# Four moves at the head of a gated attention and FFN kernel: first weights, first rows, statistics, scores

### Which function is being tuned?

```python
def attn(x, Wqkv, bqkv, Wo, bo):              # x (4, 512, 512), Wqkv (512, 384), Wo (128, 512)
    qkv = (jnp.einsum('bsc,cf->bsf', x, Wqkv) + bqkv).reshape(B, S, 3, 128)
    q, k, v = qkv[:, :, 0], qkv[:, :, 1], qkv[:, :, 2]
    p = softmax(jnp.einsum('bqd,bkd->bqk', q, k) / sqrt(128))
    return jnp.einsum('bqd,dc->bqc', jnp.einsum('bqk,bkd->bqd', p, v), Wo) + bo

def ffn(x, gate_t, up_t, down_t, gate_s, up_s, down_s):     # gate_t, up_t (1792, 512) int32 of -1, 0, 1
    gate_out = x @ (gate_t * gate_s[:, None]).T
    up_out = x @ (up_t * up_s[:, None]).T
    return (silu(gate_out) * up_out) @ (down_t * down_s[:, None]).T

xn = layernorm(x)
out = x + attn(xn, ...) * silu(ffn(xn, ...))
```

### What was edited?

The DMA of the first 256 columns of the gate weights is issued ahead of the wait for x's second tile, and gate and up weights of these columns get a semaphore each. The first high products go by weight: both gate chunks, then both up chunks. Of the first batch's rows, ScalarE applies tiles 0 and 2 and VectorE tiles 1 and 3, and the statistics of tile 2 come after tile 1 has been applied. VectorE takes the second batch's statistics and variance behind the casts of the first q and k. The first batch's scores start with the four products of high parts, and the eight with low parts follow. The sums for the norms of wqkv and wo move from ahead of gate chunk 2 to between its gate and up products.

```diff
--- before.py
+++ after.py
@@ -153,6 +153,8 @@
 
         x_loaded = [[sem(f"x_loaded{n}_{t}") for t in range(TT)] for n in range(2)]
         xout_loaded = [sem(f"xout_loaded{t}") for t in range(TT)]
+        first_gate_loaded = sem("first_gate_loaded")
+        first_up_loaded = sem("first_up_loaded")
         gu_loaded = [sem(f"gu_loaded{k}") for k in range(WP)]
         down_loaded = sem("down_loaded")
         wqkv_loaded = [sem(f"wqkv_loaded{n}") for n in range(2)]
@@ -181,7 +183,7 @@
 
         ln_step = sem("ln_step")
         first_ln_step = [sem(f"first_ln_step{t}") for t in range(TT)]
-        first_shift_made = [sem(f"first_shift_made{t}") for t in range(HT)]
+        first_shift_made = [sem(f"first_shift_made{t}") for t in range(TT)]
         first_xn_made = [sem(f"first_xn_made{t}") for t in range(TT)]
         xn_made = sem("xn_made")
         xrows_hi_made = sem("xrows_hi_made")
@@ -286,7 +288,8 @@
 
             load_x(0)
 
-            sp.wait_ge(gu_loaded[0], 32)
+            sp.wait_ge(first_gate_loaded, 16)
+            sp.wait_ge(first_up_loaded, 16)
             for n in range(2):
                 sp.dma_start(wqkv_sb[:, bass.ts(n, HC // 2)], wqkv_rows[:, bass.ts(n, HC // 2)]).then_inc(
                     wqkv_loaded[n], 16)
@@ -348,9 +351,10 @@
                 nc.gpsimd.tensor_tensor(hid_lo[:, c, :], hidden[:, c % 2, :], hid_hi[:, c, :],
                                         ALU.subtract).then_inc(lo_made, 1)
 
+            pool.dma_start(gate_w[:, :, 0:PF], gate_rows[:, :, 0:PF]).then_inc(first_gate_loaded, 16)
             pool.wait_ge(x_loaded[0][1], 16)
-            for k in range(2):
-                load_gate_up(k)
+            pool.dma_start(up_w[:, :, 0:PF], up_rows[:, :, 0:PF]).then_inc(first_up_loaded, 16)
+            load_gate_up(1)
             for b in range(B):
                 for c in range(FC):
                     take_hidden_lo(b, c)
@@ -472,9 +476,9 @@
                 nc.scalar.activation(junk[:, bass.ts(n, half)], wqkv_flat[:, bass.ts(n, half)], ACT.Square,
                                      accum_out=square_parts[:, 3 * n:3 * n + 1]).then_inc(squares_made, 1)
 
-            for t in range(HT):
-                first_apply(t)
+            first_apply(0)
             take_first_xn_hi(0)
+            first_apply(2)
             take_first_xn_hi(1)
             act.wait_ge(gu_scale_made, 1)
             nc.scalar.activation(qkv_hi[:, 1, 0:FC], gu_scale[:], ACT.Square,
@@ -777,10 +781,9 @@
             for k in range(6):
                 first_newton(0, k)
                 first_newton(1, k)
-                if k == 2:
-                    first_stats(2)
             first_shift(0)
-            first_shift(1)
+            first_apply(1)
+            first_stats(2)
             first_stats(3)
             first_variance(2)
             first_variance(3)
@@ -792,13 +795,13 @@
             for k in range(1, 6):
                 first_newton(2, k)
                 first_newton(3, k - 1)
+            first_newton(3, 5)
+            first_shift(2)
             dve.wait_ge(scales_loaded, 32)
             nc.vector.tensor_tensor(gu_scale[:], gate_s_sb[:], up_s_sb[:], ALU.mult).then_inc(gu_scale_made, 1)
-            first_apply(2)
-            first_newton(3, 5)
+            first_apply(3)
             nc.vector.tensor_scalar(tanh_scale[:], gate_s_sb[:], 0.5 / XN_SCALE, None,
                                     ALU.mult).then_inc(scales_made, 1)
-            first_apply(3)
             take_first_xn_lo(0)
             take_first_xn_lo(1)
             dve.wait_ge(gu_norm_full, 1)
@@ -835,11 +838,11 @@
                                     -SM_SCALE / QKV_SCALE / QKV_SCALE, ALU.mult, ALU.mult)
             nc.vector.tensor_scalar(attn_scale[:], w_unscale[:, 0:1], w_unscale[:, 1:2], 1.0 / QKV_SCALE,
                                     ALU.mult, ALU.mult).then_inc(norm_step, 1)
-            layernorm_stats(1)
             gate_chunk(0, 3)
-            layernorm_variance(1)
             take_qkv_hi(0, 0)
             take_qkv_hi(0, 1)
+            layernorm_stats(1)
+            layernorm_variance(1)
             layernorm_newton(1)
             gate_chunk(0, 4)
             dve.wait_ge(norm_step, NORM_STEPS + 2)
@@ -996,6 +999,19 @@
                 if b >= 1:
                     pe.wait_ge(halfy_made, b * PC)
                     pe.wait_ge(v_read, b + 1)
+                if b == 0:
+
+                    pe.wait_ge(qkv_hi_made, 2)
+                    for t in range(TT):
+                        nc.tensor.matmul(row_bank(t), qkv_hi[:, 0, bass.ts(t, P)], qkv_hi[:, 1, :], start=True,
+                                         stop=False)
+                    pe.wait_ge(qkv_lo_made, 2)
+                    for t in range(TT):
+                        cols = bass.ts(t, P)
+                        nc.tensor.matmul(row_bank(t), qkv_lo[:, 0, cols], qkv_hi[:, 1, :], start=False, stop=False)
+                        nc.tensor.matmul(row_bank(t), qkv_hi[:, 0, cols], qkv_lo[:, 1, :], start=False,
+                                         stop=True).then_inc(scores_full, 1)
+                    return
                 pe.wait_ge(qkv_lo_made, b * 3 + 2)
                 for t in range(TT):
                     cols = bass.ts(t, P)
@@ -1031,6 +1047,14 @@
                     pe.wait_ge(o_lo_made, b + 1)
                     nc.tensor.matmul(wo_bank(t), oT_lo[:, rows], wo_hi[:], start=False, stop=True).then_inc(wo_full, 1)
 
+            def norms_of_weights():
+                pe.wait_ge(xlo_made, HC)
+                pe.wait_ge(squares_made, 4)
+                nc.tensor.matmul(NORM_BANK, ones[:], square_parts[:, 0:2], start=True, stop=False)
+                nc.tensor.matmul(NORM_BANK[:, 0:1], ones[:], square_parts[:, 3:4], start=False, stop=False)
+                nc.tensor.matmul(NORM_BANK[:, 0:1], ones[:], square_parts[:, 4:5], start=False,
+                                 stop=True).then_inc(norms_full, 1)
+
             def gate_chunk(b, c):
                 n = b * FC + c
                 if b == 0 and c % 2 == 0:
@@ -1039,6 +1063,8 @@
                     pe.wait_ge(gact_made, n - 1)
                 products(gate_bank(c), [(gate_w[:, j, bass.ts(c, P)], half[:, b % 2, j, :])
                                         for j in range(HC) for half in (xn_hi, xn_lo)]).then_inc(gate_full, 1)
+                if n == 2:
+                    norms_of_weights()
                 if n >= 2:
                     pe.wait_ge(hidden_made, n - 1)
                 products(up_bank(c), [(up_w[:, j, bass.ts(c, P)], half[:, b % 2, j, :])
@@ -1066,14 +1092,12 @@
                                                     stop=(c == FC - 1 and half is hid_lo))
                     last.then_inc(down_full, 1)
 
-            def first_chunk_hi(c, h):
+            def first_hi(bank, w, c, h):
                 cols = bass.ts(h, HS)
-                pe.wait_ge(gu_loaded[0], 32)
-                for bank, w in ((gate_bank(c), gate_w), (up_bank(c), up_w)):
-                    for j in range(HC):
-                        pe.wait_ge(xhi_made, 2 * h + j // 2 + 1)
-                        nc.tensor.matmul(bank[:, cols], w[:, j, bass.ts(c, P)], xn_hi[:, 0, j, cols],
-                                         start=(j == 0), stop=False)
+                for j in range(HC):
+                    pe.wait_ge(xhi_made, 2 * h + j // 2 + 1)
+                    nc.tensor.matmul(bank[:, cols], w[:, j, bass.ts(c, P)], xn_hi[:, 0, j, cols], start=(j == 0),
+                                     stop=False)
 
             def first_chunk_lo(c, h):
                 cols = bass.ts(h, HS)
@@ -1096,24 +1120,24 @@
             warm_up(WARM_UP[1])
             transpose_first_xn(1)
             warm_up(WARM_UP[2])
-            first_chunk_hi(0, 0)
-            first_chunk_hi(1, 0)
+            pe.wait_ge(first_gate_loaded, 16)
+            first_hi(gate_bank(0), gate_w, 0, 0)
+            first_hi(gate_bank(1), gate_w, 1, 0)
+            pe.wait_ge(first_up_loaded, 16)
+            first_hi(up_bank(0), up_w, 0, 0)
+            first_hi(up_bank(1), up_w, 1, 0)
             transpose_first_xn(2)
             transpose_first_xn(3)
             first_chunk_lo(0, 0)
             first_chunk_lo(1, 0)
-            first_chunk_hi(0, 1)
+            first_hi(gate_bank(0), gate_w, 0, 1)
+            first_hi(up_bank(0), up_w, 0, 1)
             first_chunk_lo(0, 1)
             pe.wait_ge(gu_square_made, 1)
             nc.tensor.matmul(GU_NORM_BANK, ones[:], square_parts[:, 2:3], start=True, stop=True).then_inc(gu_norm_full, 1)
-            first_chunk_hi(1, 1)
+            first_hi(gate_bank(1), gate_w, 1, 1)
+            first_hi(up_bank(1), up_w, 1, 1)
             first_chunk_lo(1, 1)
-            pe.wait_ge(xlo_made, HC)
-            pe.wait_ge(squares_made, 4)
-            nc.tensor.matmul(NORM_BANK, ones[:], square_parts[:, 0:2], start=True, stop=False)
```

(3 more changed lines are left out.)

### What does the profiler show before the change?

One profiled execution on the slowest core, in us unless ns is written; L12 is line 12 of the kernel. 1 busy time (PEld: TensorE's weight loads), 2 busy tenths in 40 slices (PEclk: granted clock), 3 DMA queues, 4 the chain that ended last, 5 costly groups with the idle time before them and its releaser, 6 DMA issues.

```text
span 371.7 us, 5454 instructions
## 1 busy us (share of the span) xinstructions
PE 364.4 (98%) x2108; PEld 191.0 (51%) x2108; DVE 217.9 (59%) x455; ACT 137.8 (37%) x241; POOL 119.7 (32%) x113
## 2 busy tenths in 40 slices
PE   8998999999999999999999999999999999999996
PEld 7843464464474444644456444464447444444445
DVE  6679877756666654367647756233256665443336
ACT  3563564325116543243312744233211654334101
POOL 4056548837101234433600134433200123433100
PEclk9999999999999999999999999999999999999999
DMA  8999875950014444000013443000001440000011
GB/s 167 291 311 140 109 119 86 174 54 1 30 71 136 98 104 131 0 3 0 5 53 121 108 99 71 2 1 2 0 30 71 136 97 9 2 0 1 2 56 56
DMA packets 54585, 27.36 MB, mean 74 GB/s; under 512 B 39328, under 2 KB 48544, under 8 KB 54560
## 3 DMA queue, kind: packets, MB, share of 16 engines
q1 hardware_dynamic: 39504, 21.51, 21.5%
q0 software_dynamic: 14624, 5.51, 13.0%
q10 hardware_dynamic: 432, 0.02, 0.1%
HBM read 20.99 MB, written 4.19 MB: 68 GB/s over the span
## 4 chain that ended last, share of the span: by engine, by line
PE 91%; DVE 5%; ACT 1%; DMA 1%; issue 1%; POOL 1%; DVEq 0%; ACTq 0%
PE psum L942 53%; PE psum L1064 26%; PE psum L959 3%; PE psum L964 1%; PE psum L1012 1%; PE psum L1030 1%; PE psum L1029 1%; PE psum L1018 1%; PE psum L1032 1%; PE psum L1013 1%; DVE hidden L731 1%; PE psum L1075 1%; DMA x_both<-in_x 1%; DVE gate_act L725 1%; PE psum L1083 1%
## 5 line engine op out<-in xcount | busy, mean ns | idle before, releaser
L348 POOL TENSOR_TENSOR hid_lo<-hidden,hid_hi 128x512 f16<-128x512 f32 x56 | 65.5, 1170 | 208.7 <-ACT hid_hi L454 208.6
L1064 PE MATMUL psum<-down_w,hid_hi 128*128 128x512 f16 (+2 forms) x336 | 88.8, 308 | 0.0
L1064 PE MATMUL psum<-down_w,hid_lo 128*128 128x512 f16 (+2 forms) x336 | 88.4, 308 | 0.0
L942 PE MATMUL psum<-xn_hi,up_w 128*128 128x512 f16 x216 | 81.9, 379 | 0.0
L942 PE MATMUL psum<-xn_lo,up_w 128*128 128x512 f16 x216 | 81.9, 379 | 0.0
L942 PE MATMUL psum<-xn_lo,gate_w 128*128 128x512 f16 x216 | 81.9, 379 | 0.0
L942 PE MATMUL psum<-xn_hi,gate_w 128*128 128x512 f16 x216 | 81.9, 379 | 0.0
L454 ACT ACTIVATE hid_hi<-hidden 128x512 f16<-128x512 f32 x56 | 35.2, 629 | 96.6 <-DVE hidden L731 96.6
L725 DVE SCALAR_TENSOR_TENSOR gate_act<-gate_act,psum 128x512 f32<-128x512 f32 x56 | 38.4, 686 | 51.0 <-ACT gate_act L449 50.9
L731 DVE SCALAR_TENSOR_TENSOR hidden<-gate_act,hid_scale,psum 128x512 f32<-128x512 f32 x56 | 41.9, 748 | 10.5 <-PE psum L942 9.3
L449 ACT ACTIVATE gate_act<-psum,tanh_scale 128x512 f32<-128x512 f32 x56 | 38.1, 681 | 22.4 <-PE psum L942 21.6
(11 more groups left out here) (128 smaller groups left out, 405.2 us busy)
## 6 DMA issues: line engine op xcount, KB each, us to landing
x_both<-in_x SPq DMA_DIRECT2D x16, 256.0 KB, 3.9
x_out<-in_x SPq DMA_DIRECT2D x16, 256.0 KB, 3.8
out<-x_out SPq DMA_DIRECT2D x12, 256.0 KB, 2.0
gate_w<-in_gate_t POOLq DMA_DIRECT2D x7, 256.0 KB, 4.7
up_w<-in_up_t POOLq DMA_DIRECT2D x7, 256.0 KB, 5.2
down_w<-in_down_t POOLq DMA_DIRECT2D x4, 448.0 KB, 9.1
wqkv_sb<-in_wqkv SPq DMA_DIRECT2D x2, 384.0 KB, 4.8
out<-x_out SPq DMA_DIRECT2D x4, 128.0 KB, 1.7
```

Of the source, the lines that this page charges most:

```text
L348: nc.gpsimd.tensor_tensor(hid_lo[:, c, :], hidden[:, c % 2, :], hid_hi[:, c, :], ALU.subtract).then_inc(lo_made, 1)
L942: last = nc.tensor.matmul(out, stationary, moving, start=(n == 0), stop=(n == len(terms) - 1))
L1064: last = nc.tensor.matmul(down_bank(n, lo, hi), half[:, c, bass.ts(t, P)], down_w[:, c, lo:hi], start=(c == 0 and half is hid_hi), stop=(c ...
```

### What were the times without the change?

| | |
|---|---|
| time, median of 3 runs | 373.52 us (373.42 to 373.71) |
| the profiled execution: its time, its span | 373.51 us, 371.7 us |
| granted TensorE clock over the span | 1.00 (2.4 GHz) |
| busy: TensorE | 364.4 us (98%) |
| busy: VectorE | 217.9 us (59%) |
| busy: ScalarE | 137.8 us (37%) |
| busy: GpSimd | 119.7 us (32%) |
| chain that ended last | TensorE 91%, VectorE 5%, ScalarE 1%, DMA 1%, GpSimd 1% |

### What was expected?

TensorE, busy 98% of the span, was taken to bound the kernel. Gains of 1.56 (scores), 0.2 (sum of squares) and 0.3 us (start) made about 2.1 us, so 373.5 becomes 371.4 us, range 370.8 to 372.6.

### What happened to the run time?

The kernel needs nearly the same time, 0.18% less.

The changed kernel takes 372.87 us (median of 14 runs, 372.06 to 374.24) against 373.53 us (373.15 to 374.51) before: a ratio of 0.9982 with a 95% interval of 0.9974 to 0.9989, 0.66 us less. The time lies above the range of 370.8 to 372.6, and the gain is a third of the 2.1 us forecast. The profiled execution took 373.17 us, of which 371.3 are the span. Single runs of the changed kernel lie 2.2 us apart.

What follows compares the result with a forecast made beforehand.

Steps and rivals of the forecast that it cites:

- TensorE bounds the kernel: Whole kernel: TensorE is busy 98% of the span, so what it gains before 37 us should reach the end whole.
- the first gate product come at 9.85 instead of 10.54 us: Start of the kernel: the first gate product could start near 9.85 us; 0.3 us net was estimated for the start.
- chain of the first rows: Start: tile 2's statistics (0.69 us) leave it, and two applies that took 1.52 us on one engine run side by side.
- the 1.56 us wait ahead of the scores: Before the first scores: TensorE's wait for the low parts of q and k goes, all 1.56 us gained.
- the 0.23 us wait of the sums of squares: Sum over the weights' squares: moved behind a gate chunk, it should no longer wait; 0.2 us gained.
- x's second tile lands 0.3 to 0.7 us later: Start: first gate weights move while x arrives on DMA engines 98% busy, so the tile may land 0.3 to 0.7 us later.
- a slower outcome: VectorE's statistics ahead of gate chunk 4 delay TensorE, and delayed x costs more than the start gains: about 374.3 us, chance 0.05.
- the bank releases of chunks 6 and 7: In the slower case, TensorE waits about 1.5 us for these because VectorE does statistics and Newton steps first.

### Why was the prediction wrong?

The change makes the kernel 0.66 us faster (373.53 to 372.87), where 2.1 us were forecast. There are two main causes, each shown by a run that takes it away alone: the moved statistics leave VectorE late, and a block of warm-up matmuls keeps the first rows waiting.

**VectorE's chain takes back 1.1 us.** The prediction held that TensorE bounds the kernel and that no wait of it is listed from 37 us on, so that all it gains before that reaches the end whole. That step failed. An empty list of waits tells that the other engines are in time, not by how much. Before, the low part of v was ready at 58.2 us for a product at 59.60: 1.4 us of slack. The change brought TensorE 1.75 us ahead at the scores and VectorE's chain 0.74 us behind (its gate chunk 4 at 39.12 instead of 38.38; 0.34 of that is the later start of this execution), and TensorE waited 0.94 us there; by the starts of its matmuls its lead fell by 1.1 us. VectorE fell behind, instead of coming ahead with TensorE, because the statistics were moved behind the casts of q and k: in the time they left, VectorE sat 1.52 us without work (0.57 before), until ScalarE had read q. With two of the four statistics put in that gap, the time is 371.37 us; counted from the first gate product, its profiled execution is 1.1 us shorter than the changed kernel's (361.2 against 362.3). With all of them ahead of the casts, as before, it is 372.4 us, so the move as it was made gained nothing over leaving them there.

**The warm-up block keeps the start's gain.** The prediction let the first rows be ready earlier, the first gate product come at 9.85 instead of 10.54 us, and booked 0.3 us of it, as x might land late. Its chain of the first rows left out the block of warm-up matmuls that TensorE runs ahead of the first transposes. Before, that block ended at 7.8 us, ahead of the rows (8.3 us); its end differs between executions. In one profiled execution of the changed kernel the rows are ready at 7.60 us, and the block holds the transposes until 9.04 and the first gate product until 11.08. In the other, x's second tile was late and the rows came at 8.67 us, about when the block ended, so the transposes start at 8.82 and the product at 10.88; there the two can't be told apart. But a late x is not what holds the median: with the first gate weights issued behind x's second tile again, x was on time in the profile, and the time stayed at 373.0 us. With 18 instead of 22 matmuls in the block, and nothing else altered, the changed kernel takes 372.2 us: what had been hidden behind the wait for the rows had become the first thing that the kernel waits for. In the four profiled executions of these three kernels the time counted from the first gate product is 362.2 to 362.3 us, while that product starts anywhere from 9.79 to 11.08 us, so all that sets them apart lies ahead of it.

How firm this is: the ratios to the kernel before, 0.9954 to 0.9978 with the short block and 0.9974 to 0.9989 with the full one, just overlap. Six runs with the short block lie within 0.5 us, fourteen of the changed kernel within 2.2; but six runs with the full block and half of the statistics in the gap lay within 0.8, so how much of the scatter is the block's stays open. Half of the statistics in the gap and the short block were not run together.

The other steps:
- That the 1.56 us wait ahead of the scores goes: right. The scores start at 35.30 us directly behind chunk 4, and the low parts are ready at 35.4.
- That the 0.23 us wait of the sums of squares goes: right, none is listed. From the first gate product to the scores TensorE gained 2.1 us on the kernel before (from 0.34 behind to 1.75 ahead), more than the 1.56 and 0.2 us that were summed for it; so these terms held, and what failed is that they reach the end.
- That x's second tile lands 0.3 to 0.7 us later because of the early gate weights: wrong as a rule. VectorE's statistics of it started 0.9 us late (5.10 us) in one profile, at 4.1 to 4.3 us in five others with the same early issue (4.2 before), and the early issue alone added to the kernel before left its time as it was (373.59 us). The early weights may help: in the two variants of the changed kernel that issue them behind x, TensorE waited 0.56 and 0.49 us for the up weights of chunk 4. With the statistics half in the gap the time is 371.37 us with them and 372.35 without, but there a wait of 1.0 us for the second batch's turned rows came as well.
- That a slower outcome would come through VectorE's statistics ahead of gate chunk 4: the right engine, but it was given 5 chances in 100 and only a whole slowdown; the wait came at the product of probabilities and v, and not at the bank releases of chunks 6 and 7.

What stays open: what TensorE loses at the output projection, where its lead falls from 0.57 to 0.09 us in two short gaps that the list of waits doesn't have (0.24 come back at the second batch's projection). The run with half of the statistics in the gap loses the same 0.48 us there, and the one with all of them ahead of the casts nothing. Open too: why TensorE waited 1.0 us for the second batch's turned rows in two of the profiles (with all statistics ahead of the casts, and with half of them in the gap and the gate weights behind x), and not in the others.

### What carries over to other kernels?

Before a gain on the engine that is always busy is booked to the end, read by how much each of its inputs is early behind the change: the smallest of these slacks caps the gain, and whatever moves the feeding engine later comes off it too. Work that is moved out of a chain belongs in the gap that the move opens, not behind it; here half of it fitted, and that brought back 1.1 us. A filler sized for an old arrival time (a warm-up, a prefetch) has to be cut when the arrival comes earlier, and runs that suddenly scatter can be a sign that something with a varying length has come onto the path.

### What did the runs show of the hardware?

- The same 44 warm-up passes from 1.14 us on took 6.65, 7.68 and 8.06 us in three profiles, as the distance of their starts went from 0.21 to 0.11 us at 4.3, 6.4 and 7.25 us, with TensorE at work on them from the first on; the granted clock in the profile's rows reads 1.00 throughout. The ratio of these distances, 1.9, is near that of the two levels, 1.2 and 2.4 GHz; that the clock is what changed is read from this ratio alone. The Trainium skill, in "TensorE: Matmul & The Clock Gate", section "What's actually happening", says that TensorE starts at the slow level, that activity releases the fast one, and that the moment differs by about 0.5 us either way from run to run; the traces fit the first two, and against the third they show moments 3 us apart, which decides here.
- VectorE's operations on 128x4 elements took 1.11 and 1.08 us while GpSimd subtracted, and 0.16 us right after, in the kernel before:

```profile
34.80 1.11 DVE L611 TENSOR_TENSOR rs_t<-rs_y 128x4 f32<-128x4 f32 x1
35.94 1.08 DVE L614 SCALAR_TENSOR_TENSOR rs_u<-rs_t,var_eps 128x4 f32<-128x4 f32 x1
37.05 0.16 DVE L619 SCALAR_TENSOR_TENSOR rs_y<-rs_u,rs_y 128x4 f32<-128x4 f32 x1
```

That GpSimd is the cause was not tried. VectorE's statistics on 128x512 elements were not slower beside GpSimd's subtraction: two took 1.27 us beside one (at 33.29 us in the kernel with half of the statistics in the gap) and 1.28 us with GpSimd idle (at 8.26 us in the changed kernel).
